# Adding the constant half of the encoder scores on ScalarE instead of by constant products on TensorE

## The edit

The constant products are taken out. Unit 0 is squared as before, then ScalarE waits for that square and adds 0.5 to the whole unit in place (fp32, 128 x 1024); only this second pass signals `sq_done`, on which TensorE (for the score buffer), VectorE and GpSimd wait.

```diff
--- before.py
+++ after.py
@@ -135,7 +135,7 @@
         qS = [view(24576, [N], F16), hTf[:, 1536:2048].bitcast(F16)]
         kS = [view(26624, [N], F16), view(32832, [N], F16)]
         vS = [view(28672, [VROW], F16), view(34880, [VROW], F16)]
-        halves = view(39040, [P], F16)
+        half_bias = view(39040, [1], F32)
         half_counts = view(39296, [BT, 2], F32)
         low_rows = view(39360, [1], F32)
         ke32 = view(32832, [PAIRS * P], F32)
@@ -320,6 +320,7 @@
         slot = [sem("slot0_loaded"), sem("slot1_loaded")]
         s_ready = sem("scores_ready")
         sq_done = sem("squared")
+        enc_sq = sem("encoder_squared")
         mk_done = sem("masked")
         lo_done = sem("a_lo_done")
         av_done = sem("a_buffers_free_and_units_done")
@@ -486,7 +487,7 @@
             gp.memset(vencst[:, :, :, HD:HD + 1], 1.0)
             gp.memset(vencst[:, :, :, VW - 1:VW], 0.0)
             gp.memset(sqb[:], SQ_BIAS)
-            gp.memset(halves, 0.5)
+            gp.memset(half_bias, 0.5)
             gp.memset(low_rows, 0.0).then_inc(low_cleared, 1)
             gp.wait_ge(low_cleared, 1)
             gp.memset(low_rows[32:64, :], -1.0)
@@ -662,7 +663,13 @@
                 act.wait_ge(s_ready, i + 1)
                 if g >= A_BUFS:
                     act.wait_ge(av_done, g + 1 - A_BUFS)
-                nc.scalar.activation(A32[g % A_BUFS], Sb[i % S_BUFS], ACT.Square, bias=sqb[:, 0:1], scale=SQ_SCALE).then_inc(sq_done, 1)
+                a = A32[g % A_BUFS]
+                if g % NU == 0:
+                    nc.scalar.activation(a, Sb[i % S_BUFS], ACT.Square, bias=sqb[:, 0:1], scale=SQ_SCALE).then_inc(enc_sq, 1)
+                    act.wait_ge(enc_sq, g // NU + 1)
+                    nc.scalar.activation(a, a, ACT.Identity, bias=half_bias, scale=1.0).then_inc(sq_done, 1)
+                else:
+                    nc.scalar.activation(a, Sb[i % S_BUFS], ACT.Square, bias=sqb[:, 0:1], scale=SQ_SCALE).then_inc(sq_done, 1)
 
             def chunk_hi(j):
 
@@ -1221,12 +1228,6 @@
                     for i in range(4):
                         for s in range(2):
                             last = products(n, g, [(512 * half + P * i, s, "enc", 4 * half + i)], i == 0)
-                    for i in range(4):
-                        for s in range(2):
-                            y = ps[:, 4 + 2 * s + half, i * (HD + 1):(i + 1) * (HD + 1)]
-                            rows, vv = slice(64 * s, 64 * s + 64), vencst[64 * s:64 * s + 64, n // PAIRS, n % PAIRS]
-                            mm(y, halves[rows, :], vv[:, 0:HD + 1], start=False, stop=True, skip_group_check=True)
-                            last = mm(y[:, 0:HD], halves[rows, :], vv[:, HD + 1:2 * HD + 1], start=False, stop=True, skip_group_check=True)
                     return last
 
                 def running_sums(half):
```

## The program it belongs to

```python
def taylor_exp(x):
    x2 = (x[..., :, None] * x[..., None, :]).reshape(*x.shape[:-1], FD * FD) / R2
    return jnp.concatenate([jnp.ones_like(x[..., :1]), x / RRD, x2 / RD], axis=-1)   # RRD 2, RD 4, R2 sqrt(2)
...
A_qk = jnp.tril(jnp.einsum('bhnd,bhmd->bhnm', q_f, k_f))
y1 = jnp.einsum('bhnm,bhme->bhne', A_qk, v)
A_qk2 = jnp.einsum('bhnd,bhmd->bhnm', q_f, k_enc_f)      # 64 encoder keys, not masked
y2 = jnp.einsum('bhnm,bhme->bhne', A_qk2, v_enc)
k_state = k_enc_f.sum(axis=2, keepdims=True) + jnp.cumsum(k_f, axis=2)
z = 1.0 / ((q_f * k_state).sum(axis=-1) + EPS)
out = (y1 + y2) * z[..., None]
```

## Baseline

| what | value |
| --- | --- |
| time, median of 3 runs | 542.04 us (541.9 to 542.44) |
| the profiled execution | 541.27 us, its span 539.5 us |
| busy over the span | PE 418.7 us, DVE 408.6, ACT 305.0, POOL 240.2 |
| busy from 95 to 308 us (213 us) | PE 203.19 us, DVE 190.33, ACT 169.14, POOL 93.39 |

### Profiler output for the unedited kernel

One profiled execution on the slowest core, in us unless ns is written; L12 is line 12 of the kernel. 1 busy time (PEld: TensorE's weight loads), 2 busy tenths in 40 slices (PEclk: granted clock), 3 DMA queues, 4 the chain that ended last, 5 costly groups with the idle time before them and its releaser, 6 DMA issues.

```text
span 539.5 us, 19878 instructions
## 1 busy us (share of the span) xinstructions
PE 418.7 (78%) x8165; PEld 329.4 (61%) x8165; DVE 408.6 (76%) x641; ACT 305.0 (57%) x455; POOL 240.2 (45%) x232
## 2 busy tenths in 40 slices
PE   2657799999999999999978968781323999888830
PEld 2323578777887777777766758671312776667630
DVE  5797789998899989999985958997884544434427
ACT  3545777887778888888757823340320544443422
POOL 2140345434544455345441457680006577777720
PEclk9988799999999999999997989995555999998975
DMA  8001411111111111222210110000201111111225
GB/s 275 15 5 42 141 35 33 40 37 36 37 42 43 37 36 39 69 75 76 79 44 2 43 40 1 0 2 1 78 1 34 37 51 52 50 47 55 47 93 165
DMA packets 22456, 27.42 MB, mean 51 GB/s; under 512 B 6787, under 2 KB 15363, under 8 KB 22245
## 3 DMA queue, kind: packets, MB, share of 16 engines
q1 hardware_dynamic: 19876, 21.09, 13.6%
q0 software_dynamic: 2496, 5.12, 3.2%
HBM read 13.14 MB, written 4.65 MB: 33 GB/s over the span
## 4 chain that ended last, share of the span: by engine, by line
PE 42%; DVE 23%; issue 11%; ACT 8%; POOL 7%; DMA 5%; SPq 2%; POOLq 0%; DVEq 0%; ACTq 0%
PE ps L1208 7%; PE ps L1193 6%; ACT arena L665 5%; PE ps L1209 5%; PE ps L1210 5%; DVE arena L866 4%; PE ps L1098 3%; POOL scratch_y L569 3%; PE ps L1242 3%; PE ps L1100 3%; PE ps L1099 3%; DMA C<-scratch_h,arena 2%; SPq L438 2%; POOL arena L514 2%; POOL C L556 2%
## 5 line engine op out<-in xcount | busy, mean ns | idle before, releaser
L514 POOL TENSOR_SCALAR_AFFINE_SELECT arena<-arena 128x256 f32<-128x256 f32 (+1 forms) x112 | 110.8, 1008 | 164.3 <-ACT arena L665 163.9
L866 DVE TENSOR_TENSOR arena<-arena 128x1024 f16<-128x1024 f32 x128 | 160.2, 1270 | 17.5 <-POOL arena L514 11.3
L665 ACT ACTIVATE arena<-ps,sqb 128x1024 f32<-128x1024 f32 x128 | 135.4, 1113 | 20.3 <-PE ps L1229 18.1
L1208 PEld LDWEIGHTS ps<-arena 128*128 128x128 bf16 x896 | 82.5, 97 | 30.1 <-issue 24.5
L1208 PE MATMUL ps<-arena 128*128 128x65 f16 x896 | 96.2, 195 | 1.6 <-DVE arena L866 1.0
L1209 PE MATMUL ps<-arena 128*128 128x64 f16 x896 | 95.4, 196 | 0.0
L1210 PE MATMUL ps<-arena 128*128 128x65 f16 x896 | 94.7, 193 | 0.0
L720 ACT ACTIVATE arena<-ps,b1s 128x128 f32<-128x128 f32 x156 | 44.5, 368 | 75.5 <-PE ps L1100 75.5
L1210 PEld LDWEIGHTS ps<-arena 128*128 128x128 f16 x896 | 84.1, 100 | 0.0
L1209 PEld LDWEIGHTS ps<-arena 128*128 128x128 bf16 x896 | 84.1, 98 | 0.0
L556 POOL DMA_INDIRECT C<-scratch_h,arena x39 | 41.4, 1061 | 53.8 <-DVE arena L1030 42.2
(11 more groups left out here) (236 smaller groups left out, 1302.7 us busy)
## 6 DMA issues: line engine op xcount, KB each, us to landing
arena<-w_dram SPq DMA_DIRECT2D x8, 512.0 KB, 3.7
arena<-w2h SPq DMA_DIRECT2D x64, 32.0 KB, 2.3
arena<-w2l SPq DMA_DIRECT2D x64, 32.0 KB, 2.0
C<-scratch_y SPq DMA_DIRECT2D x4, 384.0 KB, 6.5
xs<-x_dram SPq DMA_DIRECT2D x4, 256.0 KB, 3.6
arena<-wvT_dram SPq DMA_DIRECT2D x1, 1024.0 KB, 8.1
arena<-w1h SPq DMA_DIRECT2D x32, 32.0 KB, 2.0
arena<-w1l SPq DMA_DIRECT2D x32, 32.0 KB, 2.0
```

The source lines that it names most:

```text
L514: return nc.gpsimd.affine_select(out=ap, in_=ap, compare_op=ALU.is_ge, fill=0.0, base=0, pattern=[[0, ap.shape[1]], [1, P]], channel_multi ...
L665: nc.scalar.activation(A32[g % A_BUFS], Sb[i % S_BUFS], ACT.Square, bias=sqb[:, 0:1], scale=SQ_SCALE).then_inc(sq_done, 1)
L866: nc.vector.tensor_tensor(Alo[g % A_BUFS], a, hi, ALU.subtract).then_inc(lo_done, 1)
L1208: mm(y, hi[rows, off:off + P], vv[:, 0:HD + 1], start=first and m == 0, stop=True, skip_group_check=True)
```

## Forecast, written ahead of the run

TensorE was taken to bound the stage. Per pair without a chunk, +1.15 - 0.5 = +0.65 us, less some 0.15 us; ten such pairs +5 us, six with a chunk 0: 542 + 5 = 547 us, 8 in 10 between 541.5 and 553.

## Measured

Change in run time: +1.3%.

The kernel after takes 548.79 us (548.07 to 549.31), the kernel before 541.97 us: 6.8 us more, a ratio of 1.0132 with a 95% interval of 1.0104 to 1.016. The profiled execution after spans 546.9 us, against 539.5 us.

A forecast was written before the change was run, and what follows sets the result against it.

The forecast's parts named there:

- TensorE sets the pace of the pairs without a weight chunk, and the 32 constant products take 0.5 us of each.: Pairs without a chunk: TensorE's products run nearly without gaps; removing the constant ones saves 0.5 us a pair, about 8 us in 16.
- The third score unit of a pair waits for the encoder unit's square, and a second pass there costs about 1.15 us.: Third score unit, two score buffers: TensorE must wait for the added pass, estimated at 1.15 us more a pair without a chunk.
- It is the place, not ScalarE's sum of work.: Pass behind the encoder square: claimed the worst place, while ScalarE has room for about 18 us more work over the stage.
- The loss is TensorE's wait for the encoder unit's score buffer.: Third score unit: its products can't be issued before the encoder unit is squared, with no slack; 1.15 us more before TensorE continues.
- Later short waits give back 0.15 us a pair.: Pairs without a chunk: later short waits were to return some 0.15 us of the +0.65 us a pair.
- Pairs with a chunk count 0, since most of the pass hides and the lost products only shorten TensorE's waiting.: Six pairs with a chunk: VectorE takes the encoder unit late, so most of the pass hides; counted as 0 us.
- The strongest way to the other side: Third score unit: TensorE would later have waited for VectorE anyway, so the stall is absorbed; 534 us, faster given 0.13.

## Afterwards

### Why the prediction was right

The prediction said 547 us (541.5 to 553), slower with a chance of 0.8; the kernel takes 548.79 us, 6.8 us more than before. The main cause of the loss: ScalarE's second pass stands between the encoder unit's square and the three squares that followed it without a gap, and TensorE, with only two score buffers, writes new scores no faster than ScalarE squares the old ones there. The scores of the third unit of a pair now wait 1.22 us for the pass, and a pair of heads is 1.18 us longer than without it, while the products that fell away were worth 0.50 us. A pair below is the step from one pair of heads to the next; six of the 16 also split a chunk of the expert weights on ScalarE and VectorE, and one without such a chunk took 15.24 us before and takes 15.92 us.

- **TensorE sets the pace of the pairs without a weight chunk, and the 32 constant products take 0.5 us of each.** Right. With the products taken out and nothing added, the kernel took 533.85 us against 541.32 us, and such a pair 14.74 us instead of 15.24 us. The products are that cheap because they use 64 rows each: in the timeline they start two at a time, 0.03 us apart, where the weighted products over 128 rows start one at a time, 0.03 us apart. The Trainium skill states in "TensorE: Matmul & The Clock Gate", section "Part 3: Packing small matmuls — row/col tiling", that small products on different tiles of the array run at the same time. The trace agrees, with 16 of them in 0.25 us.
- **The third score unit of a pair waits for the encoder unit's square, and a second pass there costs about 1.15 us.** Right in place and size. The wait of TensorE for the pass is 1.22 us in the trace, where the kernel before let it go on at once; the pass alone, with the products kept, made the pair 16.41 us, +1.17 us. The pass itself takes 1.15 us and ends 1.18 us behind the square. The Trainium skill gives in "ScalarE: Activation LUTs", section "What ACT_TABLE_LOAD costs", about 280 + 0.833 N ns for an activation with a bias from memory, which makes an estimate of 1.13 us for N = 1024; the trace has 1.15 us.
- **It is the place, not ScalarE's sum of work.** The prediction called the place the worst one, and said in passing that ScalarE has room for the sum. With the pass moved from unit 0 to unit 4, before which and behind which ScalarE had idled (0.36 and 1.35 us), the same instructions gave 540.99 us against 541.32 us before, and a pair of 15.12 us instead of 15.92 us. "Not the sum" holds only in part: against 14.74 us without a pass, 0.38 us remained, and 0.70 us in pairs with a chunk.
- **The loss is TensorE's wait for the encoder unit's score buffer.** Right on where the wait stands, but too narrow as a cause. With VectorE released by the square and only the buffer held back by a pass over it, the pair still took 15.86 us, and TensorE waited 1.16 us; so VectorE getting the unit late isn't needed. But with the buffer given back by the square, ahead of the pass, the pair still took 15.76 us (545.16 us): the wait went to the fourth unit (0.95 us), since unit 1's square stands behind the pass. What counts is the pass's 1.15 us in ScalarE's queue at this place, more than which signal it holds back. Nor has VectorE much more slack: with the pass put behind unit 1's square, it was idle 1.68 us for unit 0, and the pair took 15.83 us (547.91 us).
- **"Later short waits give back 0.15 us a pair."** Wrong. Next to nothing was given back: TensorE's wait of 1.22 us made the pair 1.18 us longer, and the pair went from 15.24 to 15.92 us, which is -0.50 + 1.18. TensorE's waits for the other squares were 8.1 us before and 8.7 us after. Over the seven pairs 2 to 8 alone, the prediction's 0.50 us a pair is 1.3 us short of the 4.81 us measured.
- **Pairs with a chunk count 0, since most of the pass hides and the lost products only shorten TensorE's waiting.** Nearly right as a number, by two misses that offset each other. Such a pair took 15.77 us before and takes 15.93 us. Without the products and without the pass it took 15.53 us: the products were worth 0.24 us there, not 0, and the pass costs 0.40 us.
- **The strongest way to the other side**, that the stall is absorbed by later waits and 8 us are gained, did not happen. The products were worth 7.5 us by themselves, but almost none of the stall was absorbed.

The sum by measured terms for the pairs 2 to 8: 7 x (1.18 - 0.50) = 4.8 us, the 4.81 us of the trace. The pairs 0 and 1 give 1.12 us and 9 to 13 give 1.36 us; with -0.19 us in 14 and 15 the output copy of the last pair comes 7.1 us later, and the profiled span is 7.4 us longer.

### What to carry to other kernels

Price a moved piece of work twice: by what it frees where it leaves, and by the slack of everything that waits for the signal behind which it is put. Here 0.5 us of products on a full TensorE was worth its whole length, and 1.15 us on a ScalarE with a fifth of its time idle cost its whole length as well, because the encoder square was the first of four back to back and its score buffer was needed at once. Look in the order of issue for the place where two units of scores follow each other with no other work between: here, with two buffers, that is where the slower reader was felt at full length. Giving the buffer back sooner, or moving the pass one square later, only moved the wait, as the following squares still queued behind the pass. It took a place with idle time on ScalarE ahead of and behind the square to cut the cost of the pass from 1.18 to 0.38 us.

### What the runs showed of the hardware

GpSimd's mask of 128x256 took between 0.40 and 1.50 us, according to what VectorE did. Two masks of the kernel after, and the low part on VectorE that ran at the second:

```profile
149.06 0.41 POOL L515 TENSOR_SCALAR_AFFINE_SELECT arena<-arena 128x256 f32<-128x256 f32 x1 [1.27 <-ACT arena L672]
...
164.99 1.49 POOL L515 TENSOR_SCALAR_AFFINE_SELECT arena<-arena 128x256 f32<-128x256 f32 x1 [1.27 <-ACT arena L672]
```

```profile
165.00 1.21 DVE L873 TENSOR_TENSOR arena<-arena 128x1024 f16<-128x1024 f32 x1
```

The second mask ends at 166.48 us, 0.27 us behind VectorE's subtraction; the first started 0.02 us ahead of one and took 0.41 us. The mask that starts at 154.51 us, during a subtraction that ends at 154.70 us, ends at 154.96 us, again 0.26 us behind it. So these masks stood still while VectorE subtracted. The Trainium skill says in "SBUF — State Buffer", section "Summary: rules for kernel authors", that of an operation of VectorE with two inputs in SBUF and one of GpSimd that reads SBUF, the second to issue is blocked until the first ends. These rows agree on the blocking; which of the two issued first they can't tell, as the second mask, the blocked one, is recorded 0.01 us ahead of the subtraction. The masks together were busy 111.4 us before and 95.7 us after, for the same work, which accounts for GpSimd's fall from 240.2 to 225.5 us: a busy time of GpSimd holds time in which it is held up. Whether this played a part in the chunk pairs, where a mask was on the chain of waits, wasn't measured.
